# Narrower score products for the classes at the ends of a half

**Profiler page.** One profiled execution on the slowest core, in us unless ns is written; L12 is line 12 of the kernel. 1 busy time (PEld: TensorE's weight loads), 2 busy tenths in 40 slices (PEclk: granted clock), 3 DMA queues, 4 the chain that ended last, 5 costly groups with the idle time before them and its releaser, 6 DMA issues.

```text
span 352.4 us, 6964 instructions
## 1 busy us (share of the span) xinstructions
PE 324.4 (92%) x2542; PEld 158.8 (45%) x2542; DVE 163.4 (46%) x583; ACT 285.3 (81%) x276; POOL 83.9 (24%) x106
## 2 busy tenths in 40 slices
PE   3788989999899999989999999999999999999992
PEld 1642222222333333423333322233247898998992
DVE  7895014333252443250647040135106785775884
ACT  2778999999999999899999999999994776442440
POOL 5793000530100000010003676400000102777100
PEclk9999999999999999999999999999999999998998
DMA  7688999624000199940000111145733632123001
GB/s 210 226 322 279 316 329 317 199 88 183 2 1 2 39 304 390 385 171 0 2 1 18 47 45 47 47 121 143 262 91 103 202 141 104 53 55 108 19 32 35
DMA packets 36267, 47.90 MB, mean 136 GB/s; under 512 B 3683, under 2 KB 20358, under 8 KB 36230
## 3 DMA queue, kind: packets, MB, share of 16 engines
q1 hardware_dynamic: 34258, 43.86, 37.3%
q0 software_dynamic: 1536, 3.16, 3.2%
q10 hardware_dynamic: 436, 0.39, 0.4%
HBM read 26.92 MB, written 22.45 MB: 140 GB/s over the span
## 4 chain that ended last, share of the span: by engine, by line
PE 64%; DVE 13%; ACT 7%; issue 6%; DMA 5%; SPq 2%; POOL 1%; DVEq 0%; ACTq 0%
PE acc L1575 23%; PE slot L1471 14%; ACT prob L783 6%; PE slot L1662 5%; PE acc L1662 3%; PE spare L1424 3%; DMA KK<-kw 2%; PE slot L1639 2%; PE slot L1638 2%; PE slot L1640 2%; PE slot L1623 2%; DVE oT L1051 2%; PE slot L1613 1%; PE spare L1529 1%; POOL rstd L633 1%
## 5 line engine op out<-in xcount | busy, mean ns | idle before, releaser
L783 ACT ACTIVATE prob<-slot 128x1536 f32<-128x1536 f32 x171 | 236.4, 1479 | 10.5 <-PE slot L1471 9.7
L1575 PE MATMUL acc<-prob,val 128*18 128x512 f32 x1024 | 135.4, 601 | 2.4 <-DVE oT L1051 2.3
L1471 PEld LDWEIGHTS slot<-QQ,KK 32*128 32x128 f32 x768 | 43.7, 186 | 125.7 <-ACT prob L783 82.8
L1471 PE MATMUL slot<-QQ,KK 32*128 32x512 f32 (+1 forms) x768 | 92.5, 408 | 7.4 <-ACT prob L783 4.9
L633 POOL TENSOR_TENSOR rstd<-rstd,power 128x4 f32<-128x4 f32 (+1 forms) x6 | 7.5, 1242 | 161.7 <-DVE rstd L890 161.7
L801 ACT ACTIVATE prob<-slot,bcol 128x512 f32<-128x512 f32 x31 | 21.0, 689 | 28.1 <-PE slot L1640 28.1
L1575 PEld LDWEIGHTS acc<-prob,val 128*18 128x18 f32 x1024 | 17.5, 96 | 30.8 <-issue 27.6
L1313 DVE SCALAR_TENSOR_TENSOR att<-slot,cwd,att 128x128 f32<-128x128 f32 x80 | 22.5, 344 | 7.5 <-PE slot L1662 7.2
L711 POOL DMA_INDIRECT xs_d<-xtok,line x24 | 23.5, 980 | 7.5 <-issue 6.4
L721 POOL DMA_INDIRECT QQ<-ys_d,line x16 | 16.0, 1003 | 26.9 <-DMA ys_d<-prob 22.3
L1662 PEld LDWEIGHTS slot<-w2g,prob 128*128 128x128 f32 x160 | 21.6, 198 | 1.7
(11 more groups left out here) (264 smaller groups left out, 320.2 us busy)
## 6 DMA issues: line engine op xcount, KB each, us to landing
KK<-wcat SPq DMA_DIRECT2D x32, 128.0 KB, 2.1
KK<-kd SPq DMA_DIRECT2D x14, 256.0 KB, 5.2
QQ<-qd SPq DMA_DIRECT2D x14, 256.0 KB, 5.4
KK<-kw SPq DMA_DIRECT2D x14, 256.0 KB, 5.8
xs_d<-ffT SPq DMA_DIRECT2D x1, 2580.0 KB, 11.6
rows<-xs_d SPq DMA_DIRECT2D x10, 258.0 KB, 4.0
ys_d<-prob SPq DMA_DIRECT2D x10, 256.0 KB, 2.0
rows<-in_L_ffn_eW SPq DMA_DIRECT2D x2, 960.0 KB, 8.6
```

Source lines behind the costliest of these rows:

```text
L783: nc.scalar.activation(ring[:, at:at + n * CH], slot[u % 2][:, 0:n * CH], ACT.Exp, scale=SCALE).then_inc(exp_done, 1)
L1471: return mm(dst, KK[n][r, s, c * M:(c + 1) * M], QQ[n][r, lo:hi], start=True, stop=True, tile_position=(32 * q, 0))
L1575: last = mm(acc[32 * q:32 * q + 2 * HV], val[:, b, n // 2, c, q, HV * odd:HV * odd + 2 * HV], prob[:, (G * cl + q) % RING], start=c == 0 a ...
```

**Old kernel.**

| | before |
|---|---|
| time, median of 3 runs | 352.17 us |
| the profiled execution, its own time | 354.14 us |
| its span | 352.4 us |
| TensorE matmul (PE) busy | 324.4 us, 92% |
| ScalarE (ACT) busy | 285.3 us, 81% |
| VectorE (DVE) busy | 163.4 us, 46% |
| chain that ended last, PE acc L1575 | 23% |
| chain, PE slot L1471 (the scores) | 14% |
| chain, ACT prob L783 (the exponentials) | 6% |

**Computes.**

```python
h = _layernorm(x, axis=-1) * (1 + ca) + sa
q = h.reshape(B, T, H, hd).transpose(0, 2, 1, 3)
scores = jnp.einsum('bhqd,bhkd->bhqk', q, q) * scale
m = where(i % 8 == j % 8, 1.0, sigmoid(inter_palace_weight))
attn = jax.nn.softmax(scores * m, axis=-1)
out = jnp.einsum('bhqk,bhkd->bhqd', attn, q)
```

**Modification.** The big product of a block leaves out the columns that the correction writes, if these lie at either end of the half: then it has 384 columns. For the two classes in the middle of the half it stays at 512.

```diff
                 for j, blk in enumerate(blocks):
                     _, b, qh, n, c, q = section_of(blk)
-                    last = score(slot[u % 2][:, half_cols(j)], n, q, qh * CH, (qh + 1) * CH, c, 0)
+                    lo = M if c == QC * qh else 0
+                    hi = CH - M if c == QC * qh + QC - 1 else CH
+                    last = score(slot[u % 2][:, j * CH + lo:j * CH + hi], n, q, qh * CH + lo, qh * CH + hi, c, 0)
                 for j, blk in enumerate(blocks):
                     _, b, qh, n, c, q = section_of(blk)
                     if c // QC == qh:
```

**Forecast.** TensorE was taken to bind most of the attention's chain, ScalarE stretches like 40 to 80 us. Of 3.3 us saved on TensorE about 55% passes on: 1.8 us off 352.17, 350.4 us, range 348.8 to 352.0.

**After the run.** Faster: a run takes 0.51% less time than it did.

The kernel takes 350.44 us with the change (median of 22 runs, 349.32 to 352.86) against 352.48 us without it (22 runs): the recorded ratio of the two (not that of the medians) is 0.9949, 95% interval 0.9931 to 0.9966, or 1.2 to 2.4 us off. Executions with a mean granted clock of 0.995 or more took 351.95 us before (18 of the 27 that the experiments compare with) and 350.28 us with the change (15 of 22), 1.67 us less; those with a lower one took 1.3 to 1.5 us longer, whichever the kernel.

A forecast was written before the change was run, and what follows sets the result against it.

The forecast's parts named there:

- The saving in a trimmed unit: Attention scores on TensorE: taking 128 of 512 columns out of all three blocks of a unit saves 0.06 to 0.11 us.
- 3.3 us of TensorE in all: 128 of 512 blocks trimmed, 43 units' worth, 2.6 to 4.7 us; half share units with untrimmed blocks, so 3.3 us.
- 55% passed on: Attention: about 55% of TensorE's 3.3 us reaches the kernel's time, 1.8 us off 352.17 us.
- A shorter score only waits longer where ScalarE sets the pace: Attention stretches like 40 to 80 us, where ScalarE binds: shorter scores only wait longer; no separate size given.
- The other side: 384-column products starting 128 into their bank run no faster, upset row-group overlap: 0.03 us on 65 units, 354.2 us; slower 0.05.

**Why the time was predicted right, and two of its terms were not.**

The main cause: for 128 of the 512 blocks of scores, those whose correction lies at either end of the half (the end classes), the big product streams 384 columns and not 512. A unit, the three blocks that one exponential takes, is 0.055 us shorter on TensorE when all its blocks with a correction are trimmed: 41 of 171 units, 2.25 us in all. TensorE sets the pace in about half of the attention and passes nearly all of it on there: the attention ended 1.94 us sooner in the trace, and the time fell from 352.48 to 350.44 us. With the 128 columns left out at the opposite end, so that the correction overwrites as before, the kernel took 350.46 us: it is the number of columns. The forecast was 1.8 us off 352.17, 350.4 us, the product of one factor too large and one too small; that the two made up for each other is luck.

- **The saving in a trimmed unit, forecast as 0.06 to 0.11 us.** Mis-sized at its upper end. The 0.11 was a quarter of the 0.44 us that three products of 512 columns hold TensorE, as if all of it went with the columns. With every product at 384 columns, a unit without corrections fell only from 0.433 to 0.374 us, and a unit with corrections from 0.490 to 0.434: 128 columns are 0.055 to 0.06 us. If all four quarters of the width cost the same, about 0.2 of the 0.433 us do not depend on it; that is an estimate from two widths. The lower price, read from what a correction adds, was right. The Trainium skill, "TensorE: Matmul & The Clock Gate", section "Step-by-step: what each phase is for", has one column enter the array per cycle; by the estimate from its clock of 2.4 GHz 128 columns are 0.053 us. The trace's 0.055 to 0.06 us is close to that.
- **3.3 us of TensorE in all.** This is the step that failed: 2.25 us was measured. Besides the price, mixed units were wrong: trimmed blocks that share a unit with untrimmed ones were taken to give "less", but they gave all or next to nothing. Three blocks run side by side on three quarters of the rows, and a unit lasted as long as its longest quarter: beside a middle class (a block with its correction in the middle of the half: 512 columns and a correction) trimming gave next to nothing in 22 units (488 to 493 ns, 490 to 482), and beside a block with no correction it gave the whole 0.055 us. When the middle classes were trimmed too, mixed units of end and middle classes fell to 434 ns like the rest. The Trainium skill, "TensorEngine Tiling (Array Packing)", section "Key Properties", says that tiles operate independently. The trace agrees: the three products of a unit mostly start 3 to 4 ns apart, and each quarter's correction starts when its own product allows, 0.28 us after a narrow one and 0.34 after a wide one.
- **55% passed on.** The reason held, the size was low. The forecast let TensorE bind in some stretches and ScalarE in others. From 92 to 198 us, where TensorE sets the pace, 0.95 of 1.04 us arrived, and 0.24 of 0.28 from 239 us on; in ScalarE's stretches, apart from one wait, 0.27 of 0.94. That is 1.46 of 2.25 us, 65%. The wait, for a load of keys around 50 us in the profile before, added 0.48 us, which makes 1.94 us, 86%, and may be the luck of one execution. With the middle classes trimmed too the share was 67% of 5.2 us, with all products narrow 54% of 9.4 us. Cutting 0.107 us from nearly every exponential, 17.9 us, brought 3.35 us at the end of the attention, nearly all of it in ScalarE's stretches: there TensorE is close behind.
- **A shorter score only waits longer where ScalarE sets the pace.** This held: in 30 exponentials from 196 us on the change gave 0.07 us, against 0.28 us in the 26 from 101 us on.
- **The other side, narrow products that run no faster or upset the overlap, +2 us.** It did not come: units of three trimmed blocks took 0.433 us with columns that start 128 into the bank and 0.435 with columns from its start, and the worst mix lost 5 ns in the median.

Still open: how much of the 0.48 us around 50 us belongs to the change. With the wide scores and shorter exponentials the wait for that load was there as well (1.3 us); with the columns left out at the opposite end and with the middle classes trimmed it wasn't, and with all products narrow it was 0.4 us. The longest landing of these loads up to 62 us also differs from run to run, 7.5 to 8.7 us, and no run held it fixed.

**What to carry to other kernels.**

Where several narrow products run side by side on parts of the array, count the group's longest member: trimming the others saved next to nothing here, and trimming every longest one saved the columns of one. Price the width from the difference of two widths in the trace, not from the share of a group's time, since part of that time need not depend on the width (here, by estimate, about 0.2 of 0.433 us). Where two engines run almost level, let an experiment that lightens the other engine say, stretch by stretch, which is the tighter: here 17.9 us off ScalarE gave 3.35 us, only 0.17 of it from 92 to 198 us, where 1.04 us off TensorE gave 0.95.

**What was not expected of the hardware.**

Three products with corrections on three quarters of the rows take no longer than two (490 ns against 486 in the last unit, which has two blocks), and a group of three without corrections holds TensorE for 0.433 us, of which by estimate only some 0.23 us go with the columns (four times the 0.055 to 0.06 us of 128). The mean granted clock of the kernel before lay between 0.990 and 0.999 in 27 executions. In its profile TensorE was at half clock for 3.4 us in the middle of the expert stage, which none of the other five profiles shows there; that added 1.6 us to the lead of the change, nearly as much as the change itself brought, and a comparison of the two spans alone would have doubled the gain.
